# Feature order between layers, sign of the first scale, and the owner of the low parts: one change to a macaron block on one core

**Trace summary.** The page is one execution under the profiler, slowest core; times in us unless marked ns, Lnnn a source line. Parts: engine busy times, 40 slices in busy tenths (PEclk is TensorE's granted clock), DMA queues, the critical chain, the costliest instruction groups (busy, mean ns, idle before and its releaser), DMA issues.

```text
span 119.9 us, 3078 instructions
## 1 busy us (share of the span) xinstructions
PE 115.3 (96%) x1101; PEld 101.5 (85%) x1101; DVE 97.2 (81%) x317; ACT 79.1 (66%) x194; POOL 71.9 (60%) x157
## 2 busy tenths in 40 slices
PE   6989999999999999999999999999999999999990
PEld 2358899999889988989998989998989998988990
DVE  1989998986998979987997899879986974577651
ACT  4079696869595984879767696759675818554110
POOL 4673464444489999999978989944976954000000
PEclk9999999999999999999999999999999999999999
DMA  2990222234435013133234434033270000000044
GB/s 87 208 277 1 33 66 41 66 48 112 125 76 137 22 44 87 50 72 102 42 93 136 104 49 101 11 93 98 33 218 9 0 3 0 5 0 0 0 140 128
DMA packets 24936, 8.74 MB, mean 73 GB/s; under 512 B 12488, under 2 KB 24920, under 8 KB 24920
## 3 DMA queue, kind: packets, MB, share of 16 engines
q1 hardware_dynamic: 24104, 8.47, 27.9%
q10 hardware_dynamic: 816, 0.07, 0.5%
HBM read 5.12 MB, written 3.42 MB: 71 GB/s over the span
## 4 chain that ended last, share of the span: by engine, by line
PE 91%; DMA 4%; SPq 2%; DVE 0%; issue 0%
PE ps_ffn L1026 19%; PE ps_ffn L1027 19%; PE ps_ffn L1037 5%; PE ps_ffn L1038 5%; PE ps_attn L1098 5%; PE ps_ffn L1014 5%; PE ps_ffn L1013 5%; PE ps_attn L1027 4%; PE ps_attn L1026 4%; DMA wqkv<-in_w_qkv 4%; PE ps_attn L1065 3%; PE ps_attn L1074 3%; PE ps_attn L1082 3%; PE ps_attn L1089 2%; PE ps_attn L1081 1%; PE ps_attn L998 1%
## 5 line engine op out<-in xcount | busy, mean ns | idle before, releaser
L1026 PE MATMUL ps_ffn<-h_hi,w 128*128 128x256 f16 x208 | 46.8, 273 | 0.0
L1027 PE MATMUL ps_ffn<-h_lo,w 128*128 128x256 f16 x208 | 46.8, 273 | 0.0
L466 ACT ACTIVATE h_hi<-ps_ffn 128x512 f16<-128x512 f32 x26 | 15.4, 597 | 11.8 <-PE ps_ffn L1027 11.7
L1027 PEld LDWEIGHTS ps_ffn<-h_lo,w 128*128 128x128 f16 x208 | 20.4, 98 | 3.0
L1026 PEld LDWEIGHTS ps_ffn<-h_hi,w 128*128 128x128 f16 x208 | 20.4, 98 | 2.5 <-ACT w L516 0.2
L734 DVE SCALAR_TENSOR_TENSOR h_lo<-ps_ffn,h_hi 128x512 f16<-128x512 f32 x26 | 17.4, 679 | 2.0 <-ACT h_hi L466 1.9
L727 DVE SCALAR_TENSOR_TENSOR h_lo<-ps_ffn,h_hi 128x512 f16<-128x512 f32 x26 | 17.3, 676 | 1.5 <-ACT h_hi L460 1.4
L460 ACT ACTIVATE h_hi<-ps_ffn 128x512 f16<-128x512 f32 x26 | 15.3, 597 | 2.7 <-PE ps_ffn L1014 2.5
L349 POOL TENSOR_TENSOR ln_rstd<-ln_var,neg_half 128x2 f32<-128x2 f32 x20 | 14.1, 703 | 1.7
L345 POOL TENSOR_TENSOR ln_var<-ln_mv,eps 128x2 f32<-128x2 f32 x20 | 4.2, 211 | 17.3 <-DVE ln_mv L702 17.3
L699 DVE BATCH_NORM_STATS2 ln_stats<-x_sb 128x6 f32<-128x128 f32 x48 | 11.4, 279 | 2.1 <-DMA x_sb<-in_x 1.9
(11 more groups left out here) (110 smaller groups left out, 263.2 us busy)
## 6 DMA issues: line engine op xcount, KB each, us to landing
turned_blocks<-turned SPq DMA_DIRECT2D x40, 32.0 KB, 2.0
xt_rows<-turned_blocks SPq DMA_DIRECT2D x10, 128.0 KB, 2.2
neighbours<-v_rows SPq DMA_DIRECT2D x8, 128.0 KB, 2.2
v_above<-neighbours SPq DMA_DIRECT2D x8, 128.0 KB, 2.2
v_below<-neighbours SPq DMA_DIRECT2D x8, 128.0 KB, 2.5
out_y<-x_sb SPq DMA_DIRECT2D x8, 128.0 KB, 2.3
x_sb<-in_x SPq DMA_DIRECT2D x1, 512.0 KB, 5.7
x_sb<-in_x SPq DMA_DIRECT2D x2, 128.0 KB, 2.2
```

Source lines behind the costliest of these rows:

```text
L466: nc.scalar.activation(h2_hi[c][:, HALF * half:HALF * half + HALF], ps_ffn[s][:, half], ACT.Relu).then_inc(h2_hi_ready[s], 1)
L1026: nc.tensor.matmul(dst, w, h1_hi[c][:, j], start=(j == 0), stop=False)
L1027: last = nc.tensor.matmul(dst, w, h1_lo[c][:, j], start=False, stop=(j == FB - 1))
```

**Timings so far.**

| what | value |
|---|---|
| median of 3 runs | 121.57 us (121.22 to 122.63) |
| the profiled execution's own time | 121.73 us |
| its span | 119.9 us |
| TensorE matmul busy | 115.3 us, 96% |
| VectorE busy | 97.2 us, 81% |
| ScalarE busy | 79.1 us, 66% |
| GpSimd busy | 71.9 us, 60% |
| granted TensorE clock | 1.0 over the whole span |

**Task.**

```python
def ffn(x, k0, k1, k2, s0, s1, s2):
    w = lambda k: jnp.where(k, 1.0, -1.0)
    h = jnp.concatenate([x, -x], axis=-1)
    h = jax.nn.relu(s0 * (h @ w(k0))) * 2
    h = jax.nn.relu(s1 * (h @ w(k1))) * 2
    return s2 * (h @ w(k2))

def attn(x, W_qkv, b_qkv, W_vconv):
    q, k, v = jnp.split(x @ W_qkv + b_qkv, 3, axis=-1)
    A = softmax(causal(q @ k.T / sqrt(128)))
    C = w0 * v_prev + w1 * v + w2 * v_next        # taps over neighbouring rows
    return A @ C - diag(A)[:, None] * (w2 * v_next)

x = x + 0.5 * ffn(layernorm(x), ...)
x = x + attn(layernorm(x), ...)
x = x + 0.5 * ffn(layernorm(x), ...)
```

**Patch.**

- Feature m + 4f of a hidden layer, not feature 128m + f, now stands in column f of block m. The rows of k1 and k2 are then loaded as (p c), four neighbouring rows for each partition, and the engines that make w0 and w1 read the bytes with a stride of four.
- Rows that TensorE turns meet w0 without a sign (`w0_diff`); the sign comes in with `x_scale`, the factor of 64 that is applied where they are split. Rows that are turned in blocks still meet the signed w0.
- For turned rows the factor of 64 comes out of the variance, and GpSimd, not VectorE, subtracts the high part (`split_lo_turned`). Blocks of the two halves of a row lie side by side, so pieces of 256 bytes instead of 128 are written.
- (1, 3) leaves TURNED: TensorE turns those rows. The semaphores of the turns are shared out in another way.
- Of the warm-up matmuls 10 instead of 12 come first, and the single one between the jobs is gone. GpSimd makes three blocks of w1 instead of two.
- The lists of all engines are in another order. Some helpers for turned attention rows and probabilities are added, but no job uses them.

```diff
-WARM_UP = 12
+WARM_UP = 10
-TURNED = [(1, 3), (1, 4), (1, 5), (1, 6), (1, 7), (2, 0), (2, 1), (2, 2), (2, 3), (2, 4)]
+TURNED = [(1, 4), (1, 5), (1, 6), (1, 7), (2, 0), (2, 1), (2, 2), (2, 3), (2, 4)]
...
-            sp.dma_start(k1_u8[:], k1.rearrange("(c p) f -> p c f", p=P)).then_inc(k1_loaded, 16)
+            sp.dma_start(k1_u8[:], k1.rearrange("(p c) f -> p c f", p=P)).then_inc(k1_loaded, 16)
...
-            act.dma_start(k2_u8[:], k2.rearrange("(c p) f -> p c f", p=P)).then_inc(k2_loaded, 16)
+            act.dma_start(k2_u8[:], k2.rearrange("(p c) d -> p c d", p=P)).then_inc(k2_loaded, 16)
...
+            def split_lo_turned(job):
+                s, n, c = job[0], job[1], ffn_copy(job)
+                pool.wait_ge(xt_hi_ready[s], n + 1)
+                nc.gpsimd.tensor_tensor(xt_lo[c][:].rearrange("p (t q r) -> p t q r", t=T, r=R), by_blocks(xt_rows[c][:]),
+                                        xt_hi[c][:].rearrange("p (t q r) -> p t q r", t=T, r=R), ALU.subtract).then_inc(turned_lo_ready[s], 1)
...
-                nc.gpsimd.tensor_scalar(w1[:, j], k1_u8[:, j], w1_mul[:], w1_add[:], ALU.mult, ALU.add).then_inc(w1_ready[j], 1)
+                nc.gpsimd.tensor_scalar(w1[:, j].rearrange("p (m f) -> p m f", m=FB), k1_u8[:, j].rearrange("p (f m) -> p m f", m=FB), w1_mul[:], w1_add[:], ALU.mult, ALU.add).then_inc(w1_ready[j], 1)
...
             rstd(ffn1(0))
             rstd(ffn1(1))
             make_w1_block(3)
+            make_w1_block(1)
+            rstd(ffn1(2))
+            negate_tap()
             make_w1_block(2)
-            negate_tap()
-            rstd(ffn1(2))
...
                 if turn_number(job) is None:
-                    act.wait_ge(xt_done[s], n - turns + 1)
-                    src = ps_ffn[s][:, 0, 0:S]
+                    act.wait_ge(x_scale_ready, 1)
+                    act.wait_ge(xt_done[s], n - turns_before(job) + 1)
+                    nc.scalar.activation(xt_hi[c][:], ps_ffn[s][:, 0, 0:S], ACT.Copy, scale=x_scale[:]).then_inc(xt_hi_ready[s], 1)
                 else:
-                    act.wait_ge(blocks_moved[c], 80 * (same_copy + 1))
-                    src = xt_rows[c][:]
-                nc.scalar.activation(xt_hi[c][:], src, ACT.Copy, scale=XN_SCALE).then_inc(xt_hi_ready[s], 1)
+                    wait_turned(act, turn_number(job), 5)
+                    nc.scalar.copy(xt_hi[c][:].rearrange("p (t q r) -> p t q r", t=T, r=R), by_blocks(xt_rows[c][:])).then_inc(xt_hi_ready[s], 1)
...
-                src = ps_ffn[s][:, 0, 0:S] if turn_number(job) is None else xt_rows[c][:]
-                nc.vector.scalar_tensor_tensor(out=xt_lo[c][:], in0=src, scalar=XN_SCALE, in1=xt_hi[c][:],
+                nc.vector.scalar_tensor_tensor(out=xt_lo[c][:], in0=ps_ffn[s][:, 0, 0:S], scalar=x_scale[:], in1=xt_hi[c][:],
                                                op0=ALU.mult, op1=ALU.subtract).then_inc(xt_lo_ready[s], 1)
...
+                nc.vector.tensor_scalar(x_scale[:], s_half[:, 0:1], XN_SCALE, None, ALU.mult).then_inc(x_scale_ready, 1)
...
-                nc.vector.tensor_tensor(w0_diff[:], k0_u8[:, 0], k0_u8[:, 1], ALU.subtract).then_inc(w0_step, 1)
+                a, z = (k0_u8[:, c].rearrange("p (f m) -> p m f", m=FB) for c in range(2))
+                nc.vector.tensor_tensor(w0_diff[:].rearrange("p (m f) -> p m f", m=FB), a, z, ALU.subtract).then_inc(w0_step, 1)
...
             transpose_rows(ffn1(0))
             warm_up(3)
             transpose_rows(ffn1(1))
-            pe.wait_ge(w0_ready, 1)
+            pe.wait_ge(w0_step, 1)
             layer1_half(ffn1(0), 0)
-            transpose_projections()
             layer1_half(ffn1(0), 1)
-            warm_up(1)
             layer1_half(ffn1(1), 0)
             layer1_half(ffn1(1), 1)
+            transpose_projections()
             transpose_rows(ffn1(2))
```

More of the change, by code:

```diff
@@ L159, in macaron_kernel @@
         turn_done = sem("turn_done")
-        blocks_moved = {c: sem(f"blocks_moved{c}") for s in range(2) for c in range(s, FFN_COPIES, FFN_SLOTS)}
+        turned_probs = nc.dram_tensor("turned_probs", [B, P, 3, Q, R], F32, kind="Internal").ap()
+        blocks_moved = [sem(f"blocks_moved{i}") for i in range(min(TURN_SEMS, len(TURNED)))]
         SLOTS = FFN_SLOTS + ATTN_SLOTS
@@ L219, in turn_number, with prob_turn, prob_transposes, wait_turned @@
         def turn_number(job):
-            layer = 1 if job[3] < B else 2
+            layer = 0 if job[0] >= FFN_SLOTS else 1 if job[3] < B else 2
             return TURNED.index((layer, job[2])) if (layer, job[2]) in TURNED else None
         def turns_before(job):
-            slot, n = job[0], job[1]
-            before = [i for i in range(n) if FFN_JOBS[slot][i] in TURNED]
-            return len(before), sum((n - i) % (FFN_COPIES // FFN_SLOTS) == 0 for i in before)
+            if job[0] >= FFN_SLOTS:
+                return sum((0, b) in TURNED for b in range(job[2] % ATTN_SLOTS, job[2], ATTN_SLOTS))
+            return sum(j in TURNED for j in FFN_JOBS[job[0]][:job[1]])
+        def prob_turn(b):
+            return TURNED.index((3, b)) if (3, b) in TURNED else None
+        def prob_transposes(job):
+            return sum(prob_turn(b) is None for b in range(job[2] % ATTN_SLOTS, job[2], ATTN_SLOTS))
+        def wait_turned(engine, i, parts):
+            engine.wait_ge(blocks_moved[i % TURN_SEMS], 16 * (5 * (i // TURN_SEMS) + parts))
+        def by_blocks(rows):
+            return rows.rearrange("p q t r -> p t q r")
+        def normalised(job, dst, t):
+            if job[0] >= FFN_SLOTS or turn_number(job) is None:
+                return dst[:, t], x_sb[:, job[2], t]
+            return (dst[:].rearrange("p t (b j) -> p (t b j)", j=R).rearrange("p (b t j) -> p t b j", t=T, j=R)[:, t],
+                    x_sb[:, job[2], t].rearrange("p (b j) -> p b j", j=R))
+        def rows_ready(job):
+            k = job[0]
+            return turned_xn_ready[k] if k < FFN_SLOTS and turn_number(job) is not None else xn_ready[k]
         def x_part(b):
@@ L256, in keep_blocks @@
             def keep_blocks(job):
-                c, i = ffn_copy(job), turn_number(job)
+                i = turn_number(job)
                 sp.wait_ge(turn_done, i + 1)
-                for q in range(P // 32):
-                    sp.dma_start(turned_blocks[i, :, :, q].rearrange("(b r) t j -> r t b j", r=32),
-                                 turned[c][32 * q:32 * q + 32].rearrange("r t (b j) -> r t b j", j=32)).then_inc(blocks_moved[c], 16)
-            def load_turned(job):
-                c, i = ffn_copy(job), turn_number(job)
-                sp.wait_ge(blocks_moved[c], 80 * turns_before(job)[1] + 64)
-                sp.dma_start(xt_rows[c][:], turned_blocks[i].rearrange("p t q j -> p (t q j)")).then_inc(blocks_moved[c], 16)
+                if i >= TURN_SEMS:
+                    sp.wait_ge(blocks_moved[i % TURN_SEMS], 80 * (i // TURN_SEMS))
@@ new lines, in keep_blocks @@
+                for q in range(Q):
+                    part = slice(R * q, R * q + R)
+                    if job[0] < FFN_SLOTS:
+                        dst = turned_blocks[i, :, q].rearrange("(b r) k -> r b k", r=R)
+                        src = turned[ffn_copy(job)][part].rearrange("r b t j -> r b (t j)")
+                    else:
+                        dst = turned_blocks[i].rearrange("(b r) q k -> r b (q k)", r=R).rearrange("r b (t q j) -> q r t b j", t=T, j=R)[q]
+                        src = xa_turned[attn_copy(job)][part]
+                    sp.dma_start(dst, src).then_inc(blocks_moved[i % TURN_SEMS], 16)
@@ new lines, in load_turned @@
+            def load_turned(job):
+                i, n = turn_number(job), job[1]
+                wait_turned(sp, i, 4)
+                if job[0] < FFN_SLOTS:
+                    dst = xt_rows[ffn_copy(job)][:].rearrange("p q t r -> p (q t r)")
+                else:
+                    dst = xt_attn[attn_copy(job)][:]
+                    if n >= ATTN_COPIES // ATTN_SLOTS:
+                        sp.wait_ge(scores_done[job[0] - FFN_SLOTS], n - ATTN_COPIES // ATTN_SLOTS + 1)
+                sp.dma_start(dst, turned_blocks[i].rearrange("p q k -> p (q k)")).then_inc(blocks_moved[i % TURN_SEMS], 16)
@@ new lines, in keep_probs @@
+            def keep_probs(job):
+                i = prob_turn(job[2])
+                sp.wait_ge(turn_done, i + 1)
+                if i >= TURN_SEMS:
+                    sp.wait_ge(blocks_moved[i % TURN_SEMS], 80 * (i // TURN_SEMS))
+                for q in range(Q):
+                    sp.dma_start(turned_probs[job[2], :, :, q].rearrange("(b r) m j -> r m b j", r=R),
+                                 prob_turned[attn_copy(job)][R * q:R * q + R]).then_inc(blocks_moved[i % TURN_SEMS], 16)
@@ L269, in store, with load_probs @@
+            def load_probs(job):
+                i, n = prob_turn(job[2]), job[1]
+                wait_turned(sp, i, 4)
+                if n >= ATTN_COPIES // ATTN_SLOTS:
```

(92 more changed lines are left out.)

490 lines of the change are left out of this document (251 added, 239 removed).

**After the run.** The kernel now needs 0.73% more time.

| | before | after |
|---|---|---|
| median of 20 runs | 121.94 us (121.22 to 123.19) | 122.80 us (122.16 to 124.12) |
| ratio to the kernel before | | 1.0073, 95% interval 1.0053 to 1.0093 |
| span of the profiled execution | 119.9 us | 120.7 us |
| VectorE busy | 97.2 us | 93.3 us |
| GpSimd busy | 71.9 us | 78.4 us |

The change made the kernel 0.7% slower, 0.86 us between the medians. The work moved as it was written: 3.9 us less on VectorE, 6.5 us more on GpSimd, and TensorE's busy time is the same.

The account below looks back on a forecast made before the run. The prediction took TensorE to bound the kernel and summed 121.57 - 0.3 (start, net of transposes) - 0.3 (fewer gaps, shorter block trips) to about 121.0 us, with 119.6 to 123.0 us as the range.

Parts of the forecast that it names:

- a layer 2 that begins sooner: At the start: layer 2, begun at 10.46 us and needing all blocks of w1, comes forward by about 0.6 us.
- two more transposes: On TensorE at the start: the extra transposes for job (1, 3) give back 0.2 to 0.4 us, at 274 ns each.
- a freer VectorE and shorter block trips: Fewer tiny gaps, as VectorE loses nine low parts and block trips shorten: may give some 0.3 us.
- TensorE bounds the kernel: Busy in every stretch after the start, arithmetic nearly unchanged, so a gain must come from the start or hidden gaps.
- The sign of w0 and the warm-up matmuls: Start of layer 1: taking the sign off w0 gives 0.2 us, two warm-up matmuls fewer perhaps 0.3 us more.
- k1 lands 0.5 us sooner: At the start: longer pieces land k1 about 0.5 us sooner, so GpSimd's third w1 block is ready near 9.8 us.
- GpSimd over-full: From 40 to 80 us: late value taps cost several attention jobs 0.3 us each, near 123.5 us; slower by over 1%: 0.24.

**Why the prediction was wrong.**

**What was forecast.** A gain of about 0.6 us: 0.6 us from a layer 2 that begins sooner, less 0.3 us for two more transposes, plus 0.3 us from a freer VectorE and shorter block trips. Measured was a loss of 0.86 us, 0.7%. That is inside the forecast range, which reached up to 123.0 us, but on the other side, and not by the way that was named for it.

**The main cause of the loss is the order of the stores at the end, which the prediction did not look at.** The changed list of SyncE puts the stores of jobs 3, 1 and 2 behind that of job 5, whose rows come at 114.26 us. Seven stores then go out from 114.29 us on, one issue among them takes 1.35 us instead of 0.4 to 0.5 us, and two more stand behind it, so the last store is issued 0.48 us after its rows are ready (0.20 us in the kernel before). In the traces the stretch from the last residual to the end grew from 3.0 to 3.3 us. With the three stores issued ahead of that of job 5 and nothing else touched, this stretch was 2.7 us and the kernel took 122.17 us instead of 122.80 us (ratio to the kernel before 1.002, interval 0.9995 to 1.0046, instead of 1.0073, interval 1.0053 to 1.0093). With two of VectorE's steps exchanged as well it had 1.0011, and with k2 in short pieces as well 1.0013.

This takes back 0.63 of the 0.86 us, but not all of it is part of the loss: the mended order is also free of the long issue that the kernel before has (1.02 us). The new order's own share is the growth of the last stretch, 0.3 us between the two traces and 0.2 to 0.6 us over all that were taken (3.2 to 3.4 us in three, 2.8 to 3.0 us in three with the old order). The rest of the loss, about half, lies ahead of the last residual. No run separates it; the two transposes (0.22 us) and a late low part near 92 us are candidates. It is not the number of stores: in the kernel before with a seventh in the burst the stretch was 2.9 us, since only one stood behind its long issue. One trace fits less well: with the third job's rows moved, and the changed order of stores as it is, the long issue took 1.00 us and the last store was issued 0.18 us after its rows, and the stretch was still 3.2 us. What makes one issue so long was not found, and the kernel before with only four stores in the burst had a stretch of 2.7 us but no measurably shorter time (1.0003, interval 0.9980 to 1.0026).

**TensorE bounds the kernel, and its arithmetic stays.** Right: busy 115.3 us in both. The two transposes of job 3 were put at 0.2 to 0.4 us, with 0.3 us in the sum, and take 0.22 us in the trace; the kernel was not run without them.

**The sign of w0 and the warm-up matmuls (0.2 + 0.3 us).** These two were named as gains at layer 1 and not added to the sum. They did not come: layer 1 began at 7.30 us, and at 7.27 us before (7.30 to 7.63 us in four traces with the new start, 7.27 to 7.52 us in three with the old one). With fewer warm-up matmuls the first transposes did begin sooner, at 5.44 us instead of 5.81 us. The wait for the signed w0 went too, but the factor became an operand that is read for each partition. In the trace of the changed kernel ScalarE's high part took 0.47 us instead of 0.38 us and VectorE's low part 0.48 us instead of 0.42 us, both on the path, and the first had to wait for this factor until 6.17 us (it began at 6.22 us before), as the scalars landed late enough for VectorE to stand still 0.23 us for them. In the Trainium skill, ScalarE: Activation LUTs, "What ACT_TABLE_LOAD costs", a pointer operand of one value per partition adds about 93 ns to an ACTIVATE; this trace agrees, 0.09 us for the same 128x256 copy.

**k1 lands 0.5 us sooner, so GpSimd's last block of w1 is ready near 9.8 us and layer 2 begins 0.6 us sooner.** This is the step that failed, and the whole gain at the start hung on it. Layer 2 began at 10.59 us, against 10.46 us, and the block was ready at 10.25 us.

The first fault is in what layer 2 waited for. In the kernel before that was not GpSimd, whose two blocks were ready at 8.12 us, but ScalarE's second block, which ended at 10.41 us, 0.05 us ahead of layer 2. ScalarE makes it behind two high parts of hidden layer 1, and so it follows the start of layer 1: in four of the five traces with these lists layer 2 began 3.19 us after layer 1, whenever k1 had landed. Handing a block to GpSimd took that wait away, and the next ones stood right behind it: the last block at 10.25 us and the third job's rows at 10.33 us, whose transposes stand ahead of layer 2. With these rows moved behind it, layer 2 still began at 10.58 us, 0.21 us after a last block that ended at 10.37 us.

The second fault is that this last block does not follow the landing of k1. It stands behind the deviation of the third job, and that waits for the moments of this job, whose rows of x had to land. In the trace of the changed kernel with only the stores moved, GpSimd began its first blocks 0.22 us sooner (6.50 instead of 6.72 us), stood still for the moments, and began the last block 0.11 us later (9.55 instead of 9.44 us):

```profile
6.50 1.64 POOL L475 TENSOR_SCALAR w<-k_u,w_mul,w_add 128x512 f16<-128x512 uint8 x2 [0.40 <-DMA k_u<-in_k]
8.45 0.20 POOL L418 TENSOR_TENSOR ln_var<-ln_mv,eps 128x2 f32<-128x2 f32 x1 [0.30 <-DVE ln_mv L807]
...
9.55 0.81 POOL L475 TENSOR_SCALAR w<-k_u,w_mul,w_add 128x512 f16<-128x512 uint8 x1
```

Whether longer pieces land k1 sooner at all is not settled. In the changed kernel's traces GpSimd began its first block at 6.45 to 6.72 us, and in three of kernels with the old pieces at 6.42 to 6.83 us. With k1's pieces as the only change to the kernel before it began at 6.25 us and the time fell by 0.35% (0.9965, interval 0.9938 to 0.9992). But in that trace layer 1, which needs nothing of k1, had begun 0.39 us sooner, behind warm-up matmuls that took 4.29 instead of 4.80 us, and this alone accounts for its early layer 2 (10.21 us). With k2 in long pieces as well the ratio was 1.0004, and the changed kernel with k2's short pieces back could not be told from the one without (1.0013 and 1.002, both with the stores moved). So what the 0.35% comes from stays open.

**Some 0.3 us from a freer VectorE.** Not there. VectorE has 3.9 us less to do, and the time from the start of layer 2 to the last residual did not fall (106.8 us, and 106.5 us before). In the trace of the changed kernel one of its steps even comes late: the softmax weights of attention job 7 stand ahead of a low part that layer 3 of job 3 needs. The timeline of the kernel after shows this low part and TensorE's next matmul:

```profile
91.23 0.63 DVE L873 TENSOR_TENSOR diag_weight<-prob_diag,prob_inv 128x2 f32<-128x2 f32 x1
...
91.78 0.68 DVE L848 SCALAR_TENSOR_TENSOR h_lo<-ps_ffn,h_hi 128x512 f16<-128x512 f32 x1
...
92.08 0.27 PE L1145 MATMUL ps_ffn<-h_lo,w 128*128 128x256 f16 x1
...
92.52 0.23 PE L1155 MATMUL ps_ffn<-w,h_hi 128*128 128x128 f16 x1 [0.16 <-DVE h_lo L848]
```

From start to start 0.44 us pass where 0.11 us is usual. Another trace with the same order of VectorE's steps had 0.60 us there, and one had 0.12 us. With the two steps exchanged the wait was gone and the last residual came 0.22 us sooner, but the time fell by only 0.12 us (ratio 1.006, not to be told from 1.0073), and the last store was still issued at 118.28 us (118.35 us in the changed kernel).

**GpSimd over-full, the way that was feared.** The way to a slower kernel that the prediction named was that GpSimd, with too much to do from 40 to 80 us, brings the taps late and TensorE waits for them. GpSimd was busy up to 9.4 of 10 us there and TensorE waited for it nowhere in the trace. The low parts (0.67 us each, nine of them) fitted. This was the wrong danger to name.

**What to carry to other kernels.**

When a change also reorders the lists of the engines, read the end of each list first: work that was ready long ago must not stand behind a wait for the last jobs, least of all on the queue that issues the stores. Before a gain is put on a load that lands sooner, find what arrives last at the place where the work waits: here it was another engine's block, and with that out of the way two more things stood in its place. One trace of each kernel is not enough for steps of this size, as the start alone differed by 0.25 us between executions of the same lists. Where an immediate factor becomes an operand read per partition, add its price at every place on the path where it is used.

**What the runs showed of the hardware that had not been expected.**

- In a burst of six or seven stores of 128 KB, 0.4 to 0.5 us each to issue, the fifth or sixth took 0.83 to 1.49 us in each of the seven traces. With only the last four issued that late, none took over 0.45 us in three traces, and one took 0.82 us in a fourth. The Trainium skill, Perfetto Trace Analysis, "DMA Instruction — HWDGE (DVE, Sync)", says that the reported span of such an instruction is the wait for the lock of the descriptor generator, its use and the push of the semaphore, and not the movement of data. No run here tells which of these grew.
- VectorE's normalisation of the third job took 1.00 us for its two halves beside GpSimd's last block of w1 in the kernel after, and 0.59 us in the kernel before, where GpSimd worked on 128x2 tiles at that time. It is the same in the other traces: 0.95 to 1.00 us in four more with the new lists, 0.59 us in four more with the old ones (0.77 us where it was put behind a low part). That GpSimd's block slows it is what these rows suggest; it was not tried by itself.
